# Graph network, transformer layers: the one-hots of the sums built by eight operations with a per-partition value instead of one broadcast comparison

## What was changed

The eight one-hots of a block are built by eight `tensor_scalar` operations, each over one slot's 128 columns, in place of one `tensor_tensor` over 1024 with both operands broadcast. The operands are the f32 `iota_row` and `dlT` in place of the f16 `iota16` and `dl16`. The output is the same f16 tile; the semaphore is raised by the last of the eight.

```diff
                         if m >= 2:
                             v.wait_ge(s_sum, m - 1)
                             v.wait_ge(s_oh, m - 1)
-                        v.tensor_tensor(ohb_b[m % 2], bc(iota16[:, :].unsqueeze(1), [P, G, P]),
-                                        bc(dl16[:, m * G:(m + 1) * G].unsqueeze(2), [P, G, P]), ALU.is_equal).then_inc(s_ohb, 1)
+                        for k in range(G):
+                            ins = v.tensor_scalar(ohb_b[m % 2][:, k, :], iota_row[:, :], dlT[:, m * G + k:m * G + k + 1], None,
+                                                  ALU.is_equal)
+                        ins.then_inc(s_ohb, 1)
```

## What the kernel has to compute

```python
def _transformer_conv(x, src, dst, Wq, bq, Wk, bk, Wv, bv, Ws, bs):
    N = x.shape[0]
    q = (x @ Wq + bq).reshape(N, HEADS, CH)
    k = (x @ Wk + bk).reshape(N, HEADS, CH)
    v = (x @ Wv + bv).reshape(N, HEADS, CH)
    alpha = (q[dst] * k[src]).sum(-1) / jnp.sqrt(jnp.asarray(CH, x.dtype))
    amax = jax.ops.segment_max(alpha, dst, num_segments=N)
    ea = jnp.exp(alpha - amax[dst])
    denom = jax.ops.segment_sum(ea, dst, num_segments=N)
    a = ea / jnp.maximum(denom, 1e-16)[dst]
    out = jax.ops.segment_sum(a[:, :, None] * v[src], dst, num_segments=N)
    out = out.reshape(N, HEADS * CH)
    return out + x @ Ws + bs
...
h = jax.nn.relu(_transformer_conv(x, src, dst, Wq0, bq0, Wk0, bk0, Wv0, bv0, Ws0, bs0))
h = jax.nn.relu(_transformer_conv(h, src, dst, Wq1, bq1, Wk1, bk1, Wv1, bv1, Ws1, bs1))
```

## Where the time went without the edit

| what | value |
|---|---|
| time, median of 3 executions (lowest, highest) | 3735.24 us (3728.06, 3736.47) |
| time of the profiled execution; its span | 3732.47 us; 3730.6 us |
| busy in the span: PE, DVE, ACT, POOL | 1760.5, 2132.2, 375.5, 2190.0 us |
| gathers of the transformer layers (L1472, POOL) | 832, mean 1016 ns |
| comparison of the change (L1605, DVE) | 104, 1212 to 1221 ns, first start 2543.9, last 3701.6 us |
| ScalarE's copy of its result (L1490) | 104, mean 1057 ns |

### One profiled run, no edit

How to read it: one execution, slowest core, us unless ns; L and a number is a source line. 1 busy time by engine, 2 the same in 40 slices (tenths; PEclk the granted TensorE clock), 3 DMA queues, 4 the chain that set the end, 5 groups by cost and what they waited for, 6 DMA issues and landing times. The chain is left out here.

```text
span 3730.6 us, 37198 instructions
## 1 busy us (share of the span) xinstructions
PE 1760.5 (47%) x10383; PEld 1461.1 (39%) x10384; DVE 2132.2 (57%) x4988; ACT 375.5 (10%) x448; POOL 2190.0 (59%) x2250
## 2 busy tenths in 40 slices
PE   2335555222764665555333333535555454455554
PEld 1234444111762343444233333334455433345443
DVE  7563333788766778785211111526777672567767
ACT  1000000110322000000100000112121101112111
POOL 0677777000650677776577776277777307777760
PEclk8555555555886778787656565767787785778777
DMA  2555444000453311211111113344444214444430
GB/s 60 143 128 138 125 124 120 17 0 16 148 146 93 89 52 52 52 52 46 57 52 52 53 53 45 97 131 122 119 127 123 58 51 133 125 120 123 123 100 18
DMA packets 220816, 325.10 MB, mean 87 GB/s; under 512 B 39468, under 2 KB 146213, under 8 KB 220655
## 3 DMA queue, kind: packets, MB, share of 16 engines
q0 software_dynamic: 80192, 192.68, 20.0%
q1 hardware_dynamic: 132975, 116.72, 10.9%
q10 hardware_dynamic: 7488, 13.63, 1.4%
HBM read 271.66 MB, written 52.02 MB: 87 GB/s over the span
## 5 line engine op out<-in xcount | busy, mean ns | idle before, releaser
L1472 POOL DMA_INDIRECT A<-tab,i x832 | 845.2, 1016 | 460.4 <-issue 252.5
L1277 POOL DMA_INDIRECT A<-tab,A x832 | 801.2, 963 | 411.3 <-issue 253.0
L1301 PE MATMUL ps<-A 128*128 128x128 f32 x1664 | 362.9, 407 | 547.3 <-DMA A<-tab,A 542.9
L1301 PEld LDWEIGHTS ps<-A 128*128 128x128 f32 x1664 | 334.8, 308 | 582.8 <-issue 582.8
L641 POOL DMA_INDIRECT A<-tab,A x416 | 425.7, 1023 | 202.3 <-issue 126.5
L1521 PE MATMUL ps<-A 128*128 x1664 | 268.1, 328 | 186.9 <-DVE A L1586 157.4
L1592 DVE TENSOR_TENSOR A<-A,ps 128x1024 f32<-128x1024 f32 x104 | 126.8, 1219 | 379.9 <-DMA A<-tab,i 379.5
L1322 DVE TENSOR_SCALAR A<-iota_row,A 128x128 f32<-128x128 f32 x416 | 90.8, 308 | 430.8 <-PE ps L1301 417.9
L1521 PEld LDWEIGHTS ps<-A 128*128 128x128 f32 x1664 | 248.0, 237 | 197.5 <-issue 197.4
L1538 PE MATMUL ps<-A 128*128 128x128 f32 x1664 | 277.1, 335 | 48.4 <-ACT A L1490 29.6
L1538 PEld LDWEIGHTS ps<-A 128*128 128x128 f32 x1664 | 258.3, 245 | 68.2 <-issue 60.3
(11 more groups left out here) (371 smaller groups left out, 3160.0 us busy)
## 6 DMA issues: line engine op xcount, KB each, us to landing
spill<-A SPq DMA_DIRECT2D x52, 512.0 KB, 3.3
A<-spill SPq DMA_DIRECT2D x52, 512.0 KB, 4.0
A<-dl_dram SPq DMA_DIRECT2D x104, 256.0 KB
A<-tab,A POOLq DMA_INDIRECT x1248, 2.6
A<-dl_dram ACTq DMA_DIRECT2D x52, 256.0 KB, 3.4
A<-tab,i POOLq DMA_INDIRECT x832
A<-tab SPq DMA_DIRECT2D x3, 1600.0 KB, 13.4
tab<-A SPq DMA_DIRECT2D x5, 768.0 KB, 8.5
```

Source lines behind the costliest of these rows:

```text
L1277: g.indirect_dma_start(out=rows_b[n % 4][:, k, :], out_offset=None, in_=table, in_offset=bass.IndirectOffsetOnAxis(ap=idx[:, s:s + 1], axis=0)
L1301: last = pe.matmul(psf[:, ds(tiles[k], P)], oh_b[n % 2][:, k * P:(k + 1) * P], rows_b[n % 4][:, k, :], start=False, stop=False, skip_group ...
L1472: g.indirect_dma_start(out=rows_b[n % NROW][:, k, :], out_offset=None, in_=tab3, in_offset=bass.IndirectOffsetOnAxis(ap=i3[:, s:s + 1], ax ...
```

## Measured

Run time went up by 0.56%.

The kernel after takes 3755.33 us (median of 6 executions, 3753.07 to 3760.66), the kernel before 3734.62 us (median of 6, 3728.06 to 3743.36). The ratio is 1.0056, with a 95% interval of 1.0043 to 1.0069: 0.56% slower, some 21 us. The profiled execution of after took 3755.98 us; its span is 3754.2 us, 23.6 us more than the span before.

The account below looks back on a forecast made before the run. GpSimd's gathers were taken to bound the gathering passes, TensorE and VectorE to pace each other in the last. Nothing in the former plus 1 to 4 us in the latter, likeliest 2 us, gave 3737 us, range 3729 to 3745.

Parts of the forecast that it names:

- The bound: In three of five passes over a layer's blocks, GpSimd issues gathers back to back and sets the pace; 78 blocks.
- VectorE's 3 us of idle time: Gathering passes: VectorE idles 3.00 us before a block's product, waiting for gathered rows.
- The cost of the eight comparisons: Edge stages, 104 blocks: eight comparisons at near 0.2 us each, 0.45 to 0.55 us more VectorE time per block.
- 3 us of idle time swallow this: nothing on the end: Gathering passes, 78 blocks: VectorE's idle time takes up the 0.45 to 0.55 us more per block, adding nothing.
- The new ones should hold none up: Gathering passes: gathers starting under the new comparisons keep their normal 0.95 us, as under layer 1's eight small ones.
- the stretch: Gathering passes: one gather per block lasts 1.54 us, put down to the weighing product, which stays, not the old comparison.
- The last pass: 26 blocks without gathers: the slack just takes the new comparisons, 0 to 0.1 us a block.
- The sum: Last pass, both layers: block costs plus 0.5 us per layer's first block, 1 to 4 us, likeliest 2 us.
- The rival named for the slower side: 16-bit writes pace the eight at 0.3 us or hold gathers 0.15 us a block: about 3750 us; slower side 0.16.

## Afterwards

### Why the prediction was wrong

The main cause of the measured 21 us is that an operation that the change does not touch, VectorE's comparison for the look-up (L1586), now starts at a worse place within a gather and makes it last longer. The eight comparisons delay the operations behind them by 0.43 us a block. With that L1586 is issued 0.37 us behind the start of a gather and not 0.06 us (0.43 us later, less the 0.12 us by which the gather before it is longer). There it stretches that gather by 0.29 us. GpSimd sets the pace, so a longer gather goes straight into the time: 55 gathers lose 16.2 us this way in the kernel after, 6 lose 0.5 us in the kernel before: 15.7 of the 22.4 us by which all gathers together last longer. Of the rest, gathers under the eight comparisons lose 6.0 us, where 2.0 us were lost under the old one; gathers under the weighing product lose 2.0 us more, those that start under L1586 1.6 us more, and those under the scans between passes 2.3 us less. Two runs show the main cause from both sides. The kernel before with a useless 0.31 us operation ahead of L1586, and none of the new comparisons, took 3751.1 us, a ratio of 1.0058 to the kernel before. The kernel after with a useless short operation in the same place took 3732.0 us, a ratio of 1.0003.

Point by point:

- The bound was right: in the gathering passes GpSimd issues gathers back to back, always 0.30 to 0.31 us apart within a layer. GpSimd's idle time did not grow, its gathers did. VectorE's 3 us of idle time are not there in every block: of the 72 blocks of the kernel before that another one of the same pass follows, 42 have 2.5 to 5.9 us of it and 25, all among the first five of a pass, under 0.5 us. GpSimd did not wait in these either.
- The cost of the eight comparisons was right but for a little: about 0.2 us each, 1.65 us for eight (1.22 us for the one before), 0.43 us more per block, where 0.45 to 0.55 us were forecast.
- The step that failed is that in the gathering passes "3 us of idle time swallow this: nothing on the end". In its place the gathers lasted 22.4 us longer. Idle time swallows VectorE's own work. It does not swallow what that work moves: L1586 landed later within a gather. The forecast asked whether the new operations hold gathers, and not where the next holder would land. Yet the trace of before showed L1586 0.06 us behind a gather's start with its end at the gather's end, no time to spare, and showed gathers 0.07 to 0.2 us longer in the first pass, where it is issued later.
- "The new ones should hold none up" was wrong: 51 gathers that start under the eight comparisons last 0.12 us longer, 6.0 us together. The forecast took one normal gather under eight like comparisons of layer 1 as its model, and one gather is not the distribution: of the 60 that start under such comparisons there, in the kernel before, 26 last 0.05 to 0.13 us longer. The kernel after with the short operation still has 37 of these (4.2 us) and is not slower than the kernel before.
- That the stretch comes from the weighing product and not from the old comparison was right for the 73 gathers that the product stretches. The old comparison is a holder too: gathers that start early under it last 1.02 us longer, but only 2 did in the kernel before. With the comparison for the look-up moved behind the scores there were 16, and the kernel took 3756.5 us.
- The last pass, where nothing is gathered, was right block by block: but for a few blocks the addition starts 1.7 us after the comparisons begin, before and after. The sum came out by luck. Behind the last gathers there are 0.7 us more in the first layer and 2.2 us more in the second, where 1 to 4 us were forecast for both; but 1.9 of the 2.2 us are one block whose sixteen matrix multiplications took 3.48 us and not 2.03 us, at a granted clock of 0.59 and not 1.00. The kernel before with the 0.31 us operation, which has none of the new comparisons, shows the same: 3.38 us from comparison to addition in that block, and 110.1 us behind the last gather (before 108.3 us, after 110.5 us).
- The rival named for the slower side, that the eight run at a pace of 0.3 us or hold gathers up by 0.15 us a block, came close with about 3750 us, but by luck: the pace was 0.2 us, and of the 0.29 + 0.12 us that a typical block loses only the 0.12 us lie under them.

Why VectorE can hold GpSimd: the Trainium skill, "SBUF — State Buffer", section "Who interferes with whom", says that the two share one pair of SBUF ports. A VectorE instruction with two SBUF inputs keeps GpSimd's reads out, and `tensor_scalar` in a 2-port mode keeps it out wholly. No run here shows the ports themselves, and the profile does not name the mode, but L1586 takes 0.75 us for 1024 columns where the product takes 1.22 us. The traces agree: the stretched gathers belong to the product, the old comparison and the scans (two SBUF inputs each) and to L1586, the new comparisons and, for 2 gathers, a third `tensor_scalar` between passes, and none to L1592, L1594 or the additions from PSUM. The same page of the Trainium skill, section "A bandwidth-pool intuition that's wrong (but worth ruling out)", gives "blocked until DVE-end + ~115 ns" for a DMA that runs into a VectorE copy; the gathers held in their middle by L1586 end 0.12 us after it.

### What to carry to other kernels

Where GpSimd issues indirect DMAs back to back and sets the pace, read VectorE's operations by their place within a gather, not by VectorE's idle time. For each one that can hold GpSimd, note how far behind a gather's start it is issued, before the change and after it; in this kernel a shift of 0.31 us cost 0.6%, one of 0.44 us nothing. Before judging such a change as bad, try it with a small shift: the same comparisons cost 0.56% as they stood and nothing with one short operation between them and L1586.

### What the runs showed of the hardware

A gather of about 0.945 us has two places where a VectorE operation can stop it, and one where it stops VectorE. Over all traces here:

- Its start. A gather that starts while the weighing product, the old comparison or L1586 runs ends 0.80 to 0.83 us after that operation does, save a few that start within 0.08 us of its start and keep their time. So it is stretched only if more than about 0.12 us of the operation are left: the 76 gathers that start in the last 0.02 us of the old comparison keep their 0.95 us. So does one that started 0.03 us before the product.
- Its middle. With L1586 issued 0.15, 0.20, 0.25, 0.30, 0.37 us behind the gather's start, the gather lasts 0.08, 0.12, 0.16, 0.20, 0.29 us more, and 0.38 us more at 0.45 us, which only the two kernels with L1586 moved show; at 0.06 us nothing. It then ends 0.12 us after L1586.
- From about 0.5 to 0.7 us behind the start the order turns. The gather keeps its time and L1586 waits until 0.72 us behind the start: 0.22 us more for it at 0.50, 0.17 at 0.55, 0.04 at 0.66. The next gather, which starts under it with 0.21 us left, is 0.08 us longer, by the first rule.

So the cost rises with the shift, then falls at once to 0.08 us. Eight short comparisons in a row, each 0.28 us long and 0.20 us behind the one before, hold a gather up by 0.12 us or not at all (24 of the 81 that start under them in the kernel after keep their time), one 1.22 us comparison by 1.02 us if a gather starts in its first 0.1 us. GpSimd gets in between the short ones: the gather ends 0.82 us after the one that it started under, not after the last.
